# Writing the edge table in source order: straight-line scatters from the tables in place, two under way

**Profiler page.** How to read it: one execution, slowest core, us unless ns; L and a number is a source line. 1 busy time by engine, 2 the same in 40 slices (tenths; PEclk the granted TensorE clock), 3 DMA queues, 4 the chain that set the end, 5 groups by cost and what they waited for, 6 DMA issues and landing times. The chain is left out here.

```text
span 4422.4 us, 51092 instructions
## 1 busy us (share of the span) xinstructions
PE 3044.9 (69%) x11557; PEld 1584.9 (36%) x11558; DVE 1764.7 (40%) x4351; ACT 935.4 (21%) x2456; POOL 2838.9 (64%) x3191
## 2 busy tenths in 40 slices
PE   7576765477777655555566777776888887577774
PEld 6444443244444243333332222232333333222221
DVE  8466564666666562222221222263222234122123
ACT  3111111466666450000020000032000013000002
POOL 5676776566666676666656666666666667566663
PEclk8778776699899786667778999988999999799997
DMA  3211211366555153333326666643666651366665
GB/s 105 77 61 51 66 47 41 128 174 174 169 169 167 29 143 90 91 94 91 90 89 201 181 180 182 185 107 97 185 183 183 183 148 56 110 186 183 179 181 157
DMA packets 220046, 576.34 MB, mean 130 GB/s; under 512 B 63334, under 2 KB 67438, under 8 KB 219436
## 3 DMA queue, kind: packets, MB, share of 16 engines
q0 software_dynamic: 170144, 465.11, 37.3%
q1 hardware_dynamic: 49714, 109.17, 7.7%
HBM read 527.32 MB, written 46.77 MB: 130 GB/s over the span
## 5 line engine op out<-in xcount | busy, mean ns | idle before, releaser
L1646 PE MATMUL g_part<-g_rows,g_hot 128*128 x3328 | 1554.6, 612 | 634.6 <-issue 340.4
L1646 PEld LDWEIGHTS g_part<-g_rows,g_hot 128*128 128x128 f32 x3328 | 674.3, 217 | 1513.5 <-issue 1482.0
L1611 DVE TENSOR_SCALAR g_hot<-k_columns,k_rec 128x128 f32<-128x128 f32 x1248 | 353.2, 362 | 904.4 <-PE g_part L1646 519.0
L1224 POOL DMA_INDIRECT at_rows<-h_table,k_rec x392 | 389.0, 992 | 240.4 <-PE at_part L1272 99.2
L1270 PE MATMUL at_part<-at_rows,at_hot 128*128 x832 | 398.1, 563 | 163.5 <-DVE at_hot_first L1284 73.4
L1595 ACT COPY k_acc<-g_part 128x512 f32<-128x512 f32 (+1 forms) x100 | 53.2, 532 | 2156.9 <-PE g_part L1646 1221.8
L1566 POOL DMA_INDIRECT g_rows<-hidden_scaled_w,k_rec x392 | 372.3, 950 | 210.5 <-SPq L1554 100.8
L1566 POOL DMA_INDIRECT g_rows<-support,rs_rec_src x392 | 372.4, 950 | 206.4 <-issue 95.3
L1566 POOL DMA_INDIRECT g_rows<-x_w_neigh,k_rec x392 | 373.9, 954 | 203.1 <-issue 94.2
L1566 POOL DMA_INDIRECT g_rows<-x_scaled_w,k_rec x392 | 372.2, 950 | 199.1 <-issue 118.2
L675 POOL DMA_INDIRECT edges_by_dst<-fr_records,f_dst_slots x392 | 386.3, 985 | 167.6 <-issue 166.8
(11 more groups left out here) (416 smaller groups left out, 3546.2 us busy)
## 6 DMA issues: line engine op xcount, KB each, us to landing
f_rows<-low_rows SPq DMA_DIRECT2D x28, 896.0 KB
f_x_in<-in_x SPq DMA_DIRECT2D x25, 256.0 KB, 2.7
h_table<-f_h SPq DMA_DIRECT2D x25, 256.0 KB
gat_h_all<-h_table SPq DMA_DIRECT2D x5, 1280.0 KB
n_x<-in_x SPq DMA_DIRECT2D x25, 256.0 KB
x<-n_out SPq DMA_DIRECT2D x25, 256.0 KB
hidden_scaled_w<-k_acc SPq DMA_DIRECT2D x25, 256.0 KB
n_x<-x SPq DMA_DIRECT2D x25, 256.0 KB
```

The costliest lines, as they stand in the source:

```text
L1224: pool.indirect_dma_start(rows[:, e % BT, 0:F], None, h_table, bass.IndirectOffsetOnAxis(other[:, e, R_ROW:R_ROW + 1], 0)).then_inc(gather ...
L1611: dve.tensor_scalar(hot[:, j % RING, :], k.columns[:, 0:P], rec[:, j, R_LOCAL:R_LOCAL + 1], rec[:, j, R_W:R_W + 1], ALU.is_equal, ALU.mult ...
L1646: pe.matmul(part[:, bass.ds(tile[n] % BANKS, 1), 0:width].rearrange("p o f -> p (o f)"), hot[:, u % RING, :], rows[:, bass.ds(place[n], 1) ...
```

**Starting point.**

| what | value |
|---|---|
| time, median of 3 | 4417.62 us (4415.52 to 4418.07) |
| profiled execution, its own time | 4424.17 us |
| its span in the trace | 4422.4 us, mean granted clock 0.844 |
| busy: PE / DVE / ACT / GpSimd | 3044.9 / 1764.7 / 935.4 / 2838.9 us |
| DMA traffic | 576.34 MB, mean 130 GB/s |

**Reference program.**

```python
x = layernorm(x + gat(x, src, dst, edge_attr))      # attention over edges, batch norm
x = layernorm(x + gcn2(x, src, dst, edge_weight))   # h = relu(A (x W1) + b1); A (h W2) + b2, unit rows
x = layernorm(x + sage(x, src, dst, edge_weight))   # weighted mean of neighbours, two weights
# the last layer sums over the edges the other way round: it collects at src
support = x @ W3
out = segment_sum(support[dst] * edge_weight[:, None], src) + b3
x = layernorm(x + out)
```

**Change tried.** The staging buffers, the copies, the loop and the groups go. The scatters are written out one after another, each with its slots and its records read from the tables in place. There are two semaphores, used in turn: each scatter after the first two waits until the one two before it has landed. (A tile of each table has 392 columns; before, up to eight scatters were under way.)

```diff
-    row, rec = s.sb("sc_row", [P, 2, SC_EACH], I32), s.sb("sc_rec", [P, 2, SC_EACH, REC_SRC])
-    landed = [s.sem(f"sc_landed{h}") for h in range(2)]
-    staged, issued = s.sem("sc_staged"), s.sem("sc_issued")
+    AHEAD = 2
+    landed = [s.sem(f"sc_landed{h}") for h in range(AHEAD)]
 
     def program(pool):
-        def group(g, h, again):
-            at = g * SC_EACH + (first + h) * SC_EACH
-            if again:
-
-                pool.wait_ge(landed[h], g * (SC_EACH * 8))
-            pool.tensor_copy(row[:, h, :], col(slots, at, SC_EACH))
-            pool.tensor_copy(rec[:, h, :, :], col(records, at, SC_EACH)).then_inc(staged, 1)
-            pool.wait_ge(staged, g + (h + 1))
-            pool.sem_inc(issued, 1)
-            for n in range(SC_EACH):
-                pool.indirect_dma_start(table, bass.IndirectOffsetOnAxis(row[:, h, n:n + 1], 0),
-                                        rec[:, h, n, :], None).then_inc(landed[h], 16)
-
-        assert groups % 2 == 0
-        for h in range(2):
-            group(0, h, False)
-        if groups > 2:
-            with pool.Fori(1, groups // 2) as i:
-                for h in range(2):
-                    group(i * 2, h, True)
-        for h in range(2):
-            pool.wait_ge(landed[h], groups // 2 * SC_EACH * 16)
+        count = groups * SC_EACH
+        for n in range(count):
+            j = first * SC_EACH + n
+            if n >= AHEAD:
+
+                pool.wait_ge(landed[n % AHEAD], n // AHEAD * 16)
+            pool.indirect_dma_start(table, bass.IndirectOffsetOnAxis(slots[:, j:j + 1], 0),
+                                    records[:, j, :], None).then_inc(landed[n % AHEAD], 16)
+        for h in range(AHEAD):
+            pool.wait_ge(landed[h], (count - h + AHEAD - 1) // AHEAD * 16)
     return program
```

**Estimate beforehand.** Bound: the pace of GpSimd's 360 scatters in five stages, 566 us before. With two under way they would take 839 us at 2.33 us each, +273 us, giving 4690 us, range 4520 to 4890 us.

**After the run.** New time over old: 1.0064, so slower.

| | kernel before | changed kernel |
|---|---|---|
| time, median | 4417.13 us (4408.63 to 4422.40) | 4443.07 us (4437.61 to 4456.71) |
| ratio, 95% interval | | 1.0064 (1.0051 to 1.0077) |
| profiled execution, its own time | 4424.17 us | 4452.69 us |
| its span, mean granted clock | 4422.4 us, 0.844 | 4450.9 us, 0.840 |
| busy: PE / DVE / ACT / GpSimd | 3044.9 / 1764.7 / 935.4 / 2838.9 us | 3051.3 / 1768.2 / 936.2 / 2794.9 us |

The changed kernel is slower by 0.64% by the ratio; the medians are 26 us apart. The forecast was slower by 273 us.

A forecast was written before the change was run, and what follows sets the result against it.

The forecast's parts named there:

- their pace is on the path: In five of six stages GpSimd's scatters end last; the 360 scatters take 566 us together, 1.57 us each.
- fast case: All five stages: landings 2.1 us from instruction start, issue limits, up to 0.29 us saved per scatter, 4340 us; chance 0.05.
- one full trip: Descriptors, transfer, landing and GpSimd's restart, paid once per two scatters: 5.0 us for two, 2.33 us mean each, +273 us.
- first branch: Landing median 3.1 us already includes the instruction's 0.97 us: two scatters about 3.4 us, 612 us in all, +46 us.
- a gap of 6.1 us at the end of batch norm: 1534.8 to 1540.9 us, at most 5.3 us landing: would be 6.6 us for two scatters, 1188 us, +620 us.

**Why the forecast of 4690 us failed though its direction held.**

**What bounds.** The forecast held that in five of the six stages with scatters those of GpSimd end last, so that their pace is on the path. They do so in both kernels, 36.8 us after ScalarE in the changed kernel's SAGE output, 41.7 us in GAT output (1636.7 and 1678.4 us).

**What the change gives.** The forecast had the copies and their pause go, and a scatter that waits for nothing come 1.28 us after the last. Held: it is 1.27 or 1.28 us. Over the 360 scatters that gave back 74.5 us. The 0.29 us that the forecast allowed for each in its fast case (104 us in all, about 80 after the other engines' ends) was too much, though: undisturbed it is 0.21 us (5.93 / 4 less 1.27), and the rest of the 1.57 us is instructions stretched beside other work, which stay.

**What the change takes.** The forecast had each pair of scatters cost one full trip, as only two are under way. That GpSimd would wait for landings held; the size of the landing did not, nor that every pair pays for it, and this is the step that failed. The forecast put a landing at 3.7 us after the end of the instruction, so that two scatters would cost 5.0 us and one 2.33 us on average, 839 us for the 360. Measured were 596.9 us, 1.66 us each. In quiet stretches two scatters started 2.54 us apart with no wait; a landing there is at most 1.57 us after the instruction. Beside heavy traffic (GAT output) single pairs cost 4 to 5 us, and 3.9 us in the mean. Of the 360 scatters 188 did not wait at all. The landing line of the profile pointed to it: median 3.1 us before, 2.9 us after, from the start of the instruction, both of the scatters of the attention weights, the first of which run beside two large loads. The forecast's own first branch, which read it so, gave 1.7 us each and a loss of 46 us. That it came this near is in part luck, for it is the mean of stages from 1.48 us a scatter (SAGE output) to 1.94 us (GAT output). It was set aside for a gap of 6.1 us at the end of batch norm, of which up to 5.3 us was taken as landing. That gap is mostly not landing: with up to eight under way it is 6.1 us, of which the landing of the last scatter is 1.1 us (1534.8 to 1536.0 us in the trace), with two it is 6.7 us, of which again 1.1 us. A stage closed by another engine goes on after 0.7 us, so some 4 to 5 us are something else that a stage ended by GpSimd's scatters pays; what, was not tried. The Trainium skill (DMA: Bandwidth & Descriptors, section Anatomy of one DMA) puts the fixed cost of such a transfer at about 2.0 us, most of it the receipt of the write; the shortest landing here, 2.1 us, agrees, the median of 2.9 us and the longest of 8.0 us lie over it.

**The way to a faster kernel.** The forecast gave 5% to landings so short that GpSimd's issue alone limits, which would save 80 us. That was half so: 188 of the 360 scatters did not wait. But the way leads elsewhere than the forecast thought. With four or eight scatters under way and no pause each came 1.27 or 1.28 us after the last, and the kernel took 4.5% and 4.7% longer than before, because the other engines' instructions came late: after the scatters of GCN output the next stage began 97 us later with four under way, where it is 11 us in the kernel before.

**The main cause of the measured loss**: with two scatters under way instead of up to eight, GpSimd waits for landings, 111.9 us more in the five stages, 83 us of them in GAT output and GCN output; the copies gone give back 74.5 us. What stands against each other in the runs:

- With reading in place kept, eight under way and a short pause before each four scatters, the kernel took 4393.31 us, 0.9952 (0.9935 to 0.9968) of the kernel before; with two under way and no pause 4423.77 us on the same chip. So it is not the reading in place that costs.
- With the loop alone written out the ratio was 1.0002 (0.9992 to 1.0011), so it is not the straight program either.
- With the copies kept, a straight program and two under way it was 1.0080 (1.0061 to 1.0099), though that kernel's groups of four are up to 0.52 us shorter than before. Its GpSimd waited some 85 us for landings.

A run in which the depth alone goes to two, everything else being as before, was not made; the size of the two terms comes from the traces.

**What to carry to other kernels.**

When a change cuts how many transfers are under way, price the trip by what the same transfers show (the landing line, and how far apart two waited-for ones start), stage by stage with its traffic, not by the gap at a barrier, which holds more than the landing. Ask also whether every transfer pays the trip: one whose landing is over when its turn comes waits for nothing. And when a change takes a pause out of GpSimd's stream of indirect DMAs, look at whether other engines still get their instructions: rows of independent instructions with idle time "issue" show it. A copy that looks like waste may be the pause that the rest of the core lives on; here a group of four scatters left the others alone at 5.93 us and held them up at 5.68 us.

**What the runs showed of the hardware that was not expected.**

- While GpSimd issued an unbroken stream of scatters, one each 1.27 to 1.28 us, the instructions of the other engines came late. In the kernel with four scatters under way, ScalarE's activations in batch norm, 0.29 us apart with nothing to wait for, came up to 1.40 us apart from about 18 us after the stream began. It is no lack of transfer rate: the DMA engines' mean busy share was 0.03 from 3102 to 3122 us in its GCN output. There TensorE sat idle for up to 17 us at a time, ScalarE for 21 us and VectorE for 28 us.

```profile
3102.00:3122.00 20.00, 2.91 (x8) 1.24 (x6) 2.12 (x7) 1.57 (x4) 15.12 (x17) 0.59 0.03 2
...
3202.00:3222.00 20.00, 18.09 (x52) 7.77 (x50) 17.14 (x49) 10.02 (x22) 0.00 (x0) 1.00 0.32 105
```

  These are two stretches of that kernel in GCN output, during the scatters and after them; the columns are the window, its length, busy us and count of PE, PEld, DVE, ACT and POOL, the granted clock, the DMA share and GB/s. TensorE does 8 instructions in the first and 52 in the second.
- The effect is graded by the undisturbed length of a group of four. At 5.93 us (1.12 us from a group's last scatter to the next one's first) it leaves the others alone. At 5.68 us (0.88 us), with two small memsets as the pause, they ended 26 us later in GCN hidden and in GCN output, some 10 us in GAT output and SAGE output. At 5.41 us (0.60 us), with copies, eight under way and without the second semaphore's increment, the kernel was 2.1% slower, at 5.10 us (0.30 us) 4.5 to 4.7%. These kernels differ in other ways too, and the last two steps were measured on another chip than the one at 5.68 us, each beside the kernel before.
- Why instructions come late was not tried. The Trainium skill (DMA: Bandwidth & Descriptors, section Queues, rings and completion order) says that the runtime's refill has a queue row of its own on the same 16 DMA engines that serve the other rows. Whether the scatters hold it up, no run here shows. The trace has instruction packets on two queues, 8 and 14; GCN output with four under way had two of each (3042 to 3264 us), as many as before (2898 to 3056 us), but none from 3070 to 3167 us, while the scatters ran; before, the two of queue 8 came between 2928 and 3045 us, while they ran. That can be the cause of the late instructions or what follows from them; the low share of busy DMA engines speaks against mere lack of room on them.
- The same kernel before took 4489.64 us on one chip and 4414.91 us on another, 1.7% apart. On the first, the front part up to the first scatter took 803 us in the kernel with copies and eight under way, on the second 752 us in the one with the loop written out; no edit touches that part.
